# An adaLN block with a state-space scan and a top-1 expert MLP: second products one tile behind, rows that carry x2, a plain scatter

## The diff under test

- TensorE does the second product of tile j-1 after the first product of tile j.
- A row in `rows` carries x2 as well (386 floats instead of 258). The residual sum is written to `pay` and no longer to `x`. VectorE adds x2 to the scaled second product, in a second instruction, and the scatter is a plain store. The four stores of x2 to `out` are gone.
- The eight placings of the last batch go out one after the other, without scatters between them, and each batch's placing waits for one half of h2 at a time.
- Buffers: rows 10 instead of 8 (loaded 4 tiles ahead instead of 5), W1 3 instead of 4, outputs 10 instead of 6.
- Small moves: the second half of the input product of the next batch, one table load of ScalarE, halves of `shift`.

```diff
@@ -58,9 +58,9 @@
     TPH = TPG // 2
     LAST = NG - 1
     ALONE = 11
-    WGT, TOK, GB = DM, DM + 1, DM + 2
+    WGT, TOK, X2, GB = DM, DM + 1, DM + 2, 2 * DM + 2
     ROW = GB + DM
-    GROW, AHEAD, NW1, NOUT = 8, 5, 4, 6
+    GROW, AHEAD, NW1, NOUT = 10, 4, 3, 10
     WB = DH + HC
     PAD = -NA % 4
     GW = DM + NE
@@ -191,6 +191,7 @@
         w1t = [sb(f"w1t{i}", [P, WB]) for i in range(NW1)]
         hTt = [sb(f"hTt{i}", [P, P]) for i in range(2)]
         hid = [sb(f"hid{i}", [P, HC, P]) for i in range(2)]
+        y2 = [sb(f"y2{i}", [P, DM]) for i in range(2)]
         outb = [sb(f"outb{i}", [P, DM]) for i in range(NOUT)]
 
 
@@ -199,7 +200,6 @@
         th_in, ln_r_in, c_in_sem, wm_in = sem("th_in"), sem("ln_r_in"), sem("c_in_sem"), sem("wm_in")
         b2_parts, b2_ready = sem("b2_parts"), sem("b2_ready")
         gb_out, filled = sem("gb_out"), sem("filled")
-        x2_out = [sem(f"x2_out{g}") for g in range(NG)]
         b1c_ready, w1b_out = sem("b1c_ready"), sem("w1b_out")
         placed = [sem(f"placed{g}") for g in range(NG)]
         pool_step, dve_step, act_step = sem("pool_step"), sem("dve_step"), sem("act_step")
@@ -234,7 +234,8 @@
         w1_in = [sem(f"w1_in{i}") for i in range(NW1)]
         stored = [sem(f"stored{i}") for i in range(NOUT)]
         hTt_ps, hTt_ready = sem("hTt_ps"), sem("hTt_ready")
-        pre_ps, hid_ready, y_ps, outb_ready = sem("pre_ps"), sem("hid_ready"), sem("y_ps"), sem("outb_ready")
+        pre_ps, hid_ready, y_ps, y_read, outb_ready = (
+            sem("pre_ps"), sem("hid_ready"), sem("y_ps"), sem("y_read"), sem("outb_ready"))
 
 
         turn = banks[0:2]
@@ -319,12 +320,6 @@
                 sp.dma_start(pay[:, g * TPG:(g + 1) * TPG, GB:ROW],
                              modb[:, g, 2, :].unsqueeze(1).broadcast_to([P, TPG, DM])).then_inc(gb_out, 16)
 
-            def store_x2(g):
-
-                sp.wait_ge(x2_ready, 2 * g + 2)
-                sp.dma_start(out[g].rearrange("(t p) d -> p t d", p=P),
-                             x[:, g * TPG:(g + 1) * TPG, :]).then_inc(x2_out[g], 16)
-
             tile_expert, tile_row = {}, {}
 
             def read_tiles(j):
@@ -380,8 +375,6 @@
                     for r in end:
                         sp.dma_start(rows[bass.ds(r, P), :], blank[:, :]).then_inc(filled, 16)
 
-            for g in range(2):
-                store_x2(g)
             for j in range(NW1):
                 load_w1(j)
             for j in range(AHEAD):
@@ -389,10 +382,6 @@
             for j in range(NT):
                 if j + NW1 < NT:
                     load_w1(j + NW1)
-                if j == 3:
-                    store_x2(2)
-                if j == 10:
-                    store_x2(LAST)
                 if j + AHEAD == NB:
                     fill_ends()
                 if j + AHEAD < NT:
@@ -481,8 +470,10 @@
                 if t == 0:
                     pool.wait_ge(dest_ready, g + 1)
                     pool.wait_ge(weight_ready, g + 1)
+                    pool.wait_ge(h2_ready, 2 * g + 1)
+                    pool.wait_ge(gb_out, 16 * NG)
+                if t == TPH:
                     pool.wait_ge(h2_ready, 2 * g + 2)
-                    pool.wait_ge(gb_out, 16 * NG)
                 q = g * TPG + t
                 nc.gpsimd.indirect_dma_start(rows, bass.IndirectOffsetOnAxis(ap=dest[:, q:q + 1], axis=0),
                                              pay[:, q, :], None).then_inc(placed[g], 16)
@@ -490,17 +481,9 @@
             def scatter(j):
                 pool.wait_ge(row_in[j % GROW], 16 * (j // GROW + 1))
                 pool.wait_ge(outb_ready, j + 1)
-                if j == 0:
-                    pool.wait_ge(x2_out[0], 16)
-                    pool.wait_ge(x2_out[1], 16)
-                if j == NA:
-                    pool.wait_ge(x2_out[2], 16)
-                if j == NB:
-                    pool.wait_ge(x2_out[LAST], 16)
                 nc.gpsimd.indirect_dma_start(
                     out_rows, bass.IndirectOffsetOnAxis(ap=grow[j % GROW][:, TOK:TOK + 1].bitcast(I32), axis=0),
-                    outb[j % NOUT][:, :], None, bounds_check=NTOK - 1, oob_is_err=False,
-                    compute_op=ALU.add).then_inc(stored[j % NOUT], 16)
+                    outb[j % NOUT][:, :], None, bounds_check=NTOK - 1, oob_is_err=False).then_inc(stored[j % NOUT], 16)
 
             for g in range(LAST):
                 for t in range(TPG):
@@ -509,9 +492,7 @@
                 scatter(j)
             for t in range(TPG):
                 place(LAST, t)
-                if t % 2 == 1:
-                    scatter(9 + t // 2)
-            for j in range(9 + TPG // 2, NT):
+            for j in range(9, NT):
                 scatter(j)
             for q in range(NOUT):
                 pool.wait_ge(stored[q], 16 * len(range(q, NT, NOUT)))
@@ -680,6 +661,8 @@
                     norm1(2)
                 turn3(r)
                 rstd_3(r)
+                if r == LAST - 1:
+                    nc.scalar.preload_act_table_set(SILU_TANH)
                 scale3(r)
                 if r == 1:
                     rstd_1(3)
@@ -687,7 +670,6 @@
                     norm1(3)
 
 
-            nc.scalar.preload_act_table_set(SILU_TANH)
             turn_tile(0)
             silu_tile(0)
             turn_tile(1)
@@ -781,7 +763,7 @@
                         pe.wait_ge(x2T_ready, 2 * LAST + 1)
                     for t in range(TPH):
                         i = nc.tensor.transpose(turn3_bank(g, h)[:, t * P:(t + 1) * P],
-                                                x[:, g * TPG + h * TPH + t, :], ident[:, :])
+                                                pay[:, g * TPG + h * TPH + t, X2:X2 + DM], ident[:, :])
                     i.then_inc(x2T_ps, 1)
 
             def gate(g, ks=range(4)):
@@ -857,10 +839,14 @@
                 turn1(r + 1)
                 project(r + 1, 0)
                 turn2(r)
-                gate(r)
                 if r == 1:
-                    count(1)
-                project(r + 1, 1)
+                    gate(r)
+                    count(r)
+                    project(r + 1, 1)
+                else:
+                    gate(r, (0, 1))
+                    project(r + 1, 1)
+                    gate(r, (2, 3))
 
 
             tile_expert = {}
@@ -899,7 +885,7 @@
                 if j == 1:
                     pe.wait_ge(drive_ready, 2 * NG)
                 if j >= 2:
-                    pe.wait_ge(outb_ready, j - 1)
+                    pe.wait_ge(y_read, j - 1)
                 nc.tensor.matmul(y_bank(j)[:, 0:DM], ones_b[0:3, :],
                                  b2s[:, bass.ds(e, 1), :].rearrange("p o d -> p (o d)"), start=True, stop=False)
                 pe.wait_ge(hid_ready, j + 1)
@@ -919,8 +905,7 @@
             up(1)
             mix(LAST, 1)
             count(LAST - 1)
-            down(1)
-            for j in range(2, NT):
+            for j in range(2, NT + 1):
                 if j + 1 < NT:
                     turn_tile(j + 1)
                 if j == 6:
@@ -933,8 +918,9 @@
                     gate(LAST, (2, 3))
                 if j == 12:
                     count(LAST)
-                up(j)
-                down(j)
+                if j < NT:
+                    up(j)
+                down(j - 1)
 
         @block.vector
         def _(dve):
@@ -1193,18 +1179,18 @@
                                                sm2[:, g % 2, 2, t:t + 1], modb[:, g, 3, :],
                                                ALU.mult, ALU.mult).then_inc(gated_ready, 1)
                     dve.wait_ge(gated_ready, TPH * (2 * g + h + 1))
-                    V.tensor_tensor(x[:, t0:t0 + TPH, :], gated[:, h * TPH:(h + 1) * TPH, :],
+                    V.tensor_tensor(pay[:, t0:t0 + TPH, X2:X2 + DM], gated[:, h * TPH:(h + 1) * TPH, :],
                                     x[:, t0:t0 + TPH, :], ALU.add).then_inc(x2_ready, 1)
 
             def ln3(g):
                 dve.wait_ge(x2_ready, 2 * g + 2)
                 if g >= 2:
                     dve.wait_ge(hg_ready, TPG * (g - 1))
-                stats(g, lambda t: x[:, g * TPG + t, :], st3, sm3, stats3)
-
-            def shift(g):
+                stats(g, lambda t: pay[:, g * TPG + t, X2:X2 + DM], st3, sm3, stats3)
+
+            def shift(g, hs=range(2)):
                 dve.wait_ge(hg_ready, TPG * (g + 1))
-                for h in range(2):
+                for h in hs:
                     t0 = g * TPG + h * TPH
                     V.tensor_tensor(pay[:, t0:t0 + TPH, 0:DM], hg[:, h * TPH:(h + 1) * TPH, 0:DM],
                                     modb[:, g, 0, :].unsqueeze(1).broadcast_to([P, TPH, DM]),
@@ -1319,10 +1305,15 @@
             def finish(j):
                 dve.wait_ge(y_ps, j + 1)
                 dve.wait_ge(row_in[j % GROW], 16 * (j // GROW + 1))
+                if j >= 2:
+                    dve.wait_ge(outb_ready, j - 1)
```

(18 more changed lines are left out.)

## The program it belongs to

```python
mod = (silu(c) @ wmod).reshape(4, 6, 1, 128)          # sa, ca, ga, sb, cb, gb
h = layernorm(x) * (1 + ca) + sa
x = x + ga * ssm(h)            # complex diagonal scan of 64 states, then a layer norm
h = layernorm(x) * (1 + cb) + sb                      # this x is x2 below
e = argmax(softmax(h @ Wg + bg)); w = its score
y = (silu(h @ W1[e] + b1[e]) @ W2[e] + b2[e]) * w
out = x + gb * y
```

## Baseline

| | before |
|---|---|
| median of 3 runs | 261.2 us |
| profiled execution | 260.81 us, span 259.1 us |
| mean granted TensorE clock | 0.873 of full speed |
| TensorE matmul / weight load busy | 165.0 us (64%) / 136.4 us (53%) |
| VectorE / ScalarE / GpSimd busy | 112.5 (43%) / 110.3 (43%) / 108.0 us (42%) |
| DMA | 34.19 MB, mean 132 GB/s |

### Profiler output for the unedited kernel

How to read it: one execution, slowest core, us unless ns; L and a number is a source line. 1 busy time by engine, 2 the same in 40 slices (tenths; PEclk the granted TensorE clock), 3 DMA queues, 4 the chain that set the end, 5 groups by cost and what they waited for, 6 DMA issues and landing times. The chain is left out here.

```text
span 259.1 us, 4185 instructions
## 1 busy us (share of the span) xinstructions
PE 165.0 (64%) x1033; PEld 136.4 (53%) x1033; DVE 112.5 (43%) x417; ACT 110.3 (43%) x379; POOL 108.0 (42%) x114
## 2 busy tenths in 40 slices
PE   0837996765376799666767650486776666677620
PEld 0433854544265679555656640375666555566610
DVE  4867929899897956867033610001111001111100
ACT  2287377544526466434463330224334444433310
POOL 6820010017567000788820587723444444434440
PEclk9999787996559579999999995558999999999995
DMA  3799509305214524565967572864555556653000
GB/s 108 186 293 313 164 28 283 96 0 164 82 45 163 164 63 126 128 219 104 237 142 205 163 165 71 188 148 118 118 133 113 129 133 146 143 137 61 0 2 0
DMA packets 39823, 34.19 MB, mean 132 GB/s; under 512 B 5956, under 2 KB 32632, under 8 KB 39800
## 3 DMA queue, kind: packets, MB, share of 16 engines
q1 hardware_dynamic: 32416, 27.19, 37.8%
q0 software_dynamic: 7152, 6.34, 12.9%
q10 hardware_dynamic: 232, 0.40, 0.6%
HBM read 22.31 MB, written 12.05 MB: 133 GB/s over the span
## 5 line engine op out<-in xcount | busy, mean ns | idle before, releaser
L500 POOL DMA_INDIRECT out_x<-outb,grow x39 | 61.4, 1574 | 53.7 <-DVE outb L1324 44.1
L907 PE MATMUL bank<-W2s,hid 128*128 x312 | 46.9, 295 | 40.1 <-ACT hid L643 40.1
L907 PEld LDWEIGHTS bank<-W2s,hid 128*128 128x128 f32 x312 | 39.4, 198 | 45.1 <-issue 45.0
L487 POOL DMA_INDIRECT rows<-pay,dest x32 | 34.6, 1081 | 63.6 <-DVE pay L1271 55.0
L1324 DVE SCALAR_TENSOR_TENSOR outb<-bank,grow 128x128 f32<-128x128 f32 x39 | 13.6, 349 | 102.7 <-PE bank L907 102.4
L643 ACT ACTIVATE hid<-bank,w1t 128x128 f32<-128x128 f32 x156 | 44.5, 368 | 30.3 <-PE bank L884 30.1
L884 PE MATMUL bank<-hTt,w1t 128*128 128x128 f32 x312 | 43.9, 286 | 0.2 <-ACT hTt L635 0.2
L884 PEld LDWEIGHTS bank<-hTt,w1t 128*128 128x128 f32 x312 | 40.5, 203 | 0.2 <-ACT hTt L635 0.2
L635 ACT COPY hTt<-bank 128x128 f32<-128x128 f32 x39 | 10.3, 265 | 57.8 <-PE bank L874 57.8
L874 PE MATMUL bank<-ident,grow 128*128 128x128 f32 x39 | 11.3, 291 | 9.8 <-DMA grow<-rows 9.8
L752 PE MATMUL bank<-hT,BT 128*128 128x512 f32 x16 | 12.2, 857 | 5.9 <-DVE drive L1130 3.1
(11 more groups left out here) (220 smaller groups left out, 210.9 us busy)
## 6 DMA issues: line engine op xcount, KB each, us to landing
w1t<-w1b SPq DMA_DIRECT2D x39, 258.0 KB, 3.0
grow<-rows SPq DMA_DIRECT2D x39, 129.0 KB, 2.9
x<-in_L_attn_u SPq DMA_DIRECT2D x4, 512.0 KB, 5.6
W2s<-in_L_ffn_W SPq DMA_DIRECT2D x8, 256.0 KB, 5.4
w1b<-in_L_ffn_W SPq DMA_DIRECT2D x1, 2048.0 KB, 10.2
pay<-modb SPq DMA_DIRECT2D x4, 512.0 KB, 5.3
out_x<-x SPq DMA_DIRECT2D x4, 512.0 KB, 4.8
rows<-blank SPq DMA_DIRECT2D x8, 129.0 KB, 3.1
```

The lines of the kernel that those rows point to most:

```text
L487: nc.gpsimd.indirect_dma_start(rows, bass.IndirectOffsetOnAxis(ap=dest[:, q:q + 1], axis=0), pay[:, q, :], None).then_inc(placed[g], 16)
L500: nc.gpsimd.indirect_dma_start(out_rows, bass.IndirectOffsetOnAxis(ap=grow[j % GROW][:, TOK:TOK + 1].bitcast(I32), axis=0), outb[j % NOUT] ...
L907: i = nc.tensor.matmul(y_bank(j)[:, 0:DM], hid[j % 2][:, k, :], W2s[:, bass.ds(e, 1), k, :].rearrange("p o d -> p (o d)"), start=False, st ...
```

## A guess before measuring

The loop over the 39 expert tiles was taken to set the end, with no engine full there. The terms were 261 - 19 - 8 - 5 + 3 = 232 us, leaned lower to 229, range 217 to 242.

## On the chip

Change in run time: -13.7%.

| | before | after |
|---|---|---|
| median | 261.38 us (4 runs, 259.81 to 263.8) | 224.76 us (4 runs, 224.46 to 226.65) |
| ratio to before, 95% interval | | 0.863 (0.856 to 0.870) |
| span of the profiled execution | 259.1 us | 222.9 us |
| PE busy | 165.0 us (64%) | 163.7 us (73%) |
| DVE / ACT / POOL busy | 112.5 / 110.3 / 108.0 us | 124.0 / 109.9 / 84.6 us |

The kernel is 36.6 us faster, with the same work on PE. The ratio and its interval leave out runs slower by over 1.5% than the fastest of their kernel, which occur with every kernel here, and so the ratio need not equal that of the medians (0.860). First the page of the kernel after: its 40 slices (5.6 us each) and the costliest groups of the expert tiles, in the same columns as before.

What follows compares the result with a forecast made beforehand.

Steps and rivals of the forecast that it cites:

- Tail: Last batch's 22 expert tiles: second product held back one tile runs under the next SiLU, 3.47 to 2.6 us a tile, 19 us.
- The stretch ahead of the last batch: The 17 tiles before the last batch, among batch 3's side work on PE: less can be packed, about 8 us gained.
- Placing in one piece: Last batch's placing, ahead of its first tile: loses three scatters of about 1.9 us on that path, some 5 us gained.
- 3 us back for DMA contention: Expert tiles: wider rows load 66 KB more each, DMA rises from 1.7 to about 2.1 us a tile; 3 us added.
- DVE's addition: Expert tiles: DVE's extra addition, about 0.35 us a tile, is hidden.
- The slow tiles behind the idle gap: The two slow-clock tiles behind the idle gap at the last batch's placing probably remain.
- 3 us lower for the four x2 stores and the adding scatter gone: Total time: with these stores and the adding scatter gone, the forecast leaned from 232 to 229 us.
- The strongest way to the other side: Expert tiles: wider rows and three W1 buffers make each wait for DMA, about 3.6 us; 265 us. Slower by over 1%: 0.03.

## Review

### Why the prediction was right

The forecast was 229 us in a range of 217 to 242; measured were 224.76 us against 261.38. The range held and the main step was right; of the smaller steps one failed, one had the wrong reason, and one is not borne out. The main cause is the order of the products. With it alone taken back the kernel took 253.12 us, so 28.4 of the 36.6 us went; put alone into the kernel before it gave 229.74 us. PE had idled 40.1 us ahead of second products for the SiLU of the same tile, and afterwards 0.0.

- **Tail: 3.47 us a tile falls to 2.6, 19 us over 22 tiles.** Right mechanism, size too low. The 20 tiles from 18 to 38 went from 72.0 to 50.9 us, so 21.1 us, and the stretch from tile 17 to the end of the last output gave 23.7. Undisturbed tiles take 2.25 us, less than 1.06 + 1.15 + 0.3: transpose, first product, bias product and second product start 0.11, 0.99, 0.15 and 0.99 us after one another, each before the one ahead of it ends. The mean was 2.54, since some tiles waited for rows. Some 2.4 of the 21.1 us are not the order's overlap but two tiles less at the lower clock (below).
- **The stretch ahead of the last batch gives 8 us.** Tile 0 to 17 got 11.6 us shorter, which includes what the placing gave, and with only the order taken back 8.8 of them returned. But the order alone in the kernel before gained just 3.3 us there, since the rows of tile 8 then waited (5.57 us on PE) for a buffer whose scatter stood behind eight placings. With 10 instead of 8 row buffers and 10 instead of 6 output buffers it gained 9.0. The prediction did not see that the buffer counts carry part of this term.
- **Placing in one piece gives another 5 us. This step failed.** It counted POOL's issue time. From the first placing of the last batch to the first load of its rows it took 17.28 us before and 15.15 after, so 2.1 less. With four scatters put back between the placings, POOL issued the last one 4.5 us later, the next load went out 1.1 us later, and the kernel took 225.31 us, 0.55 more. In one piece the last placing took 6.02 us to land with the DMA engines at 0.82 busy; with the scatters between it took 2.66. The Trainium skill, "DMA: Bandwidth & Descriptors", section "Issuing engines are not separate DMA queues", says that transfers started by ScalarE, SyncE or GpSimd run on the same 16 DMA engines and interleave. The trace agrees: the placings landed in 4.9 us (median) and the eight fills that SyncE issued beside them in 4.4, against 2.9 and 3.1 before. Part of that is the width of the rows: narrow rows in one piece landed in 4.1 and 3.9.
- **3 us back for DMA contention, with the DMA share of a tile rising from 1.7 to 2.1 us. The reason was wrong.** From tile 18 to 38 the DMA engines were busy 0.52 of 3.60 us a tile before and 0.68 of 2.54 after, so 1.9 and 1.7 us: it fell. The plain scatter took 5.9% of their time there where the adding one took 22.7%, and the wide rows cost the loads only 8 points more. Nor do busier DMA engines slow the tiles: with narrow rows and the adding scatter, and only the order and the buffer counts changed, they took 2.25 us each at 0.85 busy. What the tail did lose, 5.9 us against 20 tiles of 2.25, came for the most part from loading rows 4 tiles ahead instead of 5. SyncE issues in program order, behind a wait for SiLU and behind register reads, so rows came late. With 5 tiles ahead and nothing else changed, tiles 18 to 38 took 46.5 us, 4.4 less, and the kernel 219.51 us.
- **DVE's addition is hidden.** Right: 292 ns a tile, with DVE idle 62.4 us for PE's second products.
- **The slow tiles behind the idle gap remain.** In part: one tile (4.18 us against 2.25) instead of three (5.36, 5.31 and 4.05 us against 3.47). After 10.76 us idle the first product of tile 16 took 1.91 us where it takes 1.06, at a granted clock of 0.50, the 1.2 GHz level; 4.18 us after the gap the clock was back at 1.00. Before the change it came back 11.88 us after the gap. Why so much earlier stays open: in the other kernels it took 3.5 to 6.6 us, 6.6 with the order taken back. The Trainium skill, "TensorE: Matmul & The Clock Gate", section "Part 1: The HAM clock gate", says that the idle array runs at half its clock and that activity releases it. By that page the products behind the gap would take about twice as long; the trace agrees (1.91 us against 1.06 after 10.76 us idle).
- **3 us lower for the four x2 stores and the adding scatter gone.** Not borne out. With the stores, the adding scatter and the narrow rows put back the kernel took 225.9 us (221.66 to 228.26), against 224.76 (224.46 to 226.65).
- **The strongest way to the other side, 3.6 us a tile by waiting for DMA,** did not come. The waits were real, but the profile shows only 2.7 us of them on PE in all, and the mean tile took 2.54 us.

The errors partly cancelled. From tile 17 to the end 23.7 us were gained where 19 less 3 had been forecast; from tile 0 to 17 it was 11.6 where 8 and 5 had been; and 0.8 fell ahead of tile 0. The sum of the forecast's terms was 232 us, and the 3 us by which it leaned lower, which no run supports, brought it nearer by luck. The wide rows and plain scatter, the most visible part of the diff, are neutral in time. With only the order and the buffer counts changed in the kernel before, the time was 223.5 us (221.18 to 227.07).

### What to carry to other kernels

When no engine is full and the tile's period is the sum of two engines' work, look for the product that waits for its own tile's activation, and put it one tile behind; the gain is about the wait in the trace times the tiles (here 1.16 us of wait a tile, and tiles of 2.25 instead of 3.47 us where nothing else held them). Then recount every look-ahead in units of the new, shorter tile: here one tile more of row loads was worth 4.4 us in the tail, and two more row buffers with four more outputs about 6. Shortening the issue of a burst of transfers gains little where the last one then waits in the DMA engines: the last placing was issued 4.5 us earlier, and the next load went out 1.1 us earlier.

### What the runs showed of the hardware

- An indirect scatter of 128 rows of 512 bytes took POOL 1.56 us when it adds to DRAM and 0.98 us when it stores. It landed in 4.1 and 3.2 us (medians with the order alone and in the kernel after).
- Over 20 tiles the adding scatters kept the 16 DMA engines busy 22.7% of the time (2,886 packets, 1.17 MB) and the plain ones 5.9% (608 packets, 1.10 MB).
- A placing of 128 rows took POOL 0.96 us (median) for rows of 1032 bytes and for rows of 1544 bytes. The width shows in the landing: in one piece eight of them landed in 4.1 and 4.9 us (medians).
- Eight placings of the wide rows in one piece landed their last one in 6.02 us (4.25 in the kernel with five tiles of look-ahead), and with scatters between them in 2.66.
- The start of tile 0 varied from 89.8 to 93.9 us over the eight profiled executions, of kernels that differ little ahead of it. Single times of these kernels should not be read closer than 2 us.
